# A decoder layer with self-attention, cross-attention and a quantised feed-forward part: causal mask of the score maxima added by VectorE, weight maximum by a TensorE transpose, maxima in two halves, loop written out, calls reordered

## What was changed

The identity matmul of the causal mask goes from `scores`; `maxima` adds the mask to the scores in PSUM and takes the negated minimum in one VectorE instruction for each of the two query tiles. The maxima of heads 0 to 7 and 8 to 15 are split, transposed, copied and sent on separately. The largest weight over the partitions is found by a TensorE transpose of a broadcast column and a VectorE reduction. The two padding-mask matmuls of a score tile become one. The loop over elements is written out. Calls in all five streams are reordered; of that the part in TensorE's `step` is shown.

```diff
-                with eng.Fori(2, NB - 2) as i:
+                for i in range(2, NB - 2):
                     step(i, i - 1, i + 1, i + 2)
...
-            def quantiser(n):
-                pool.wait_ge(wmax_ok[n], 1)
-                pool.partition_all_reduce(wmax[:, n, 1:2], wmax[:, n, 0:1], P, RMAX).then_inc(wmax_all[n], 1)
...
+            def spread_largest(n):
+                pe.wait_ge(wmax_ok[n], 1)
...
+                pe.transpose(bank[:, 7, 0:P], wmax[:, n, 0:1].broadcast_to([P, P]), ident[:]).then_inc(wmax_ps[n], 1)
...
             def scale(n, k):
-                dve.wait_ge(wmax_all[n], 1)
+                dve.wait_ge(wmax_ps[n], 1)
+                dve.tensor_reduce(wmax[:, n, 1:2], bank[:, 7, 0:P], AX_X, ALU.max).then_inc(wstep[n], 1)
+                dve.wait_ge(wstep[n], 1)
...
             def scores(a, g, rotated):
-                for bk in banks:
-                    pe.matmul(bank[:, bk, P:3 * P], ident_bf[:], causal_qk[:].rearrange("p a n -> p (a n)"),
-                              start=True, stop=False, skip_group_check=True)
                 for q in (1, 0):
                     for p in range(2):
...
                         mm = pe.matmul(halves(banks[p])[:, 1 - q, 0:keys_q], q_stack[rows, g, q * P:(q + 1) * P],
-                                       k_stack[rows, g, 0:keys_q], start=False, stop=(q == 0), skip_group_check=True)
+                                       k_stack[rows, g, 0:keys_q], start=(q == 1), stop=(q == 0), skip_group_check=True)
...
             def maxima(a, h):
-                dve.tensor_reduce(mneg[:, :, h % 2, h // 2], bank[:, h % 3, 0:3 * P].rearrange("p (c n) -> p c n", n=P),
-                                  AX_X, ALU.max, negate=True).then_inc(s_max, 1)
+                held = bank[:, score_bank(h), 0:3 * P]
+                for row, (at, bias) in enumerate(((slice(0, 2 * P), causal_qk[:].rearrange("p a n -> p (a n)")),
+                                                  (slice(2 * P, 3 * P), causal_qk[:, 1]))):
+                    last = dve.tensor_tensor_reduce(out=held[:, at], in0=held[:, at], in1=bias, scale=-1.0, scalar=HUGE,
+                                                    op0=ALU.add, op1=ALU.min,
+                                                    accum_out=mneg[:, row, h % 2, h // 2:h // 2 + 1])
+                last.then_inc(s_max, 1)
...
-            def split_max(a):
-                dve.tensor_tensor(mneg[:, 1], mneg[:, 0], mneg[:, 1], ALU.min).then_inc(m_split, 1)
+            def split_max(a, half):
+                dve.tensor_copy(mneg_s[:, half, :, :, 0, :], mneg[:, :, :, part]).then_inc(m_split, 1)
+                low(mneg_s[:, half, :, :, 1, :], mneg[:, :, :, part], mneg_s[:, half, :, :, 0, :], m_split)
...
             def scores2(b, g):
-                    for q in range(QT):
-                        pe.matmul(dst[:, q, 0:PAIR], ident_bf[:], mask_bf[:, q].rearrange("p a s -> p (a s)"),
-                                  start=(q == 0), stop=False, skip_group_check=True)
+                    pe.matmul(dst[:, :, 0:PAIR], ident_bf[:], mask_bf[:].rearrange("p q a s -> p q (a s)"),
+                              start=True, stop=False, skip_group_check=True)
...
             def step(a, b, n, m):
                 scores2(b, 0)
+                if A:
+                    scores(a, 0, rotated)
                 queries(b, 2)
                 if A:
-                    scores(a, 0, rotated)
+                    scores(a, 1, rotated)
                 queries(b, 3)
                 if A:
-                    scores(a, 1, rotated)
+                    scores(a, 2, rotated)
                 scores2(b, 1)
                 transpose2(b, 0)
                 if A:
-                    scores(a, 2, rotated)
+                    scores(a, 3, rotated)
                 weigh2(b, 0)
...
                 weigh2(b, 1)
                 if A:
+                    transpose_max(a, 0)
                     scores(a, 5, rotated)
...
-                if A:
-                    transpose_max(a)
                 weigh2(b, 3)
+                if A:
+                    transpose_max(a, 1)
+                    shifted(a, 0)
                 output2(b, 3)
```

More of the change, by code:

```diff
@@ L35 @@
 NEG = -float(2.0 ** 100)
+HUGE = 3.0e38
 LORA_SCALE = 2.0
@@ L215, in decoder_layer, with score_bank, shifted_bank @@
         y_ps, y_ok, y_st = sem("y_ps"), sem("y_ok"), sem("y_st")
-        def shifted_banks(a, g):
-            ring = (0,) if isinstance(a, int) and a == 0 else (0, 5)
-            return len(ring), ring[g % len(ring)]
+        def score_bank(h):
+            return (h if h < 10 else h + 1) % 3
+        MAX_BANKS = (1, 2)
+        def shifted_bank(a, g):
+            if a == 0 or g < 3:
+                return 0, 1
+            return (5, 2) if g % 2 else (0, 2)
         def elements(first, step, drain):
@@ L337, in residual_input, with shifts @@
                 sp.dma_start(x_res[:], x[a].rearrange("(q p) d -> p q d", p=P)).then_inc(xres_ld, 16)
-            def shifts(a):
-                sp.wait_ge(mT_ok, a + 1)
+            def shifts(a, half):
+                sp.wait_ge(mT_ok, 2 * a + half + 1)
                 sp.sem_inc(waited_sp, 1)
+                part = slice(half * HH // 2, (half + 1) * HH // 2)
                 for p in range(2):
-                    sp.dma_start(q_stack[64 * p + STK:64 * p + SX, :, :].bitcast(F32),
-                                 mnegT[p * H:(p + 1) * H, :].bitcast(F32)).then_inc(shift_ld, 16)
+                    sp.dma_start(q_stack[64 * p + STK:64 * p + SX, part, :].bitcast(F32),
+                                 mnegT[32 * half + p * HH:32 * half + (p + 1) * HH, :].bitcast(F32)).then_inc(shift_ld[half], 16)
             def context(b):
@@ L391, in first @@
                 store_keys(4)
-                weight(WO2_W)
[L393 to L397, removed]
+                store_keys(5)
+                biases()
+                shifts(0, 0)
+                store_keys(6)
+                store_keys(7)
+                weight(WQ_W)
+                shifts(0, 1)
+                weight(WO2_W)
                 store_rotated(1)
@@ L407, in first @@
                 context_values(1)
-                shifts(1)
+                shifts(1, 0)
+                shifts(1, 1)
                 stacks(2, 0)
@@ L421, in step @@
                 if A:
-                    shifts(a)
+                    shifts(a, 0)
+                    shifts(a, 1)
                     context(a)
@@ L440, in _ @@
                                pattern=[[-1, P]], channel_multiplier=1).then_inc(const_ok, 1)
-            pool.affine_select(out=causal_qk[:], in_=causal_qk[:], compare_op=ALU.is_ge, fill=NEG, base=0,
-                               pattern=[[0, 2], [-1, P]], channel_multiplier=1).then_inc(const_ok, 1)
+            pool.affine_select(out=causal_qk[:, 1], in_=causal_qk[:, 1], compare_op=ALU.is_ge, fill=NEG, base=0,
+                               pattern=[[-1, P]], channel_multiplier=1).then_inc(const_ok, 1)
             pool.wait_ge(const_ok, 2)
@@ L729, in scores, with transpose_max @@
                         mm = pe.matmul(halves(banks[p])[:, 1 - q, 0:keys_q], q_stack[rows, g, q * P:(q + 1) * P],
-                                       k_stack[rows, g, 0:keys_q], start=False, stop=(q == 0), skip_group_check=True)
+                                       k_stack[rows, g, 0:keys_q], start=(q == 1), stop=(q == 0), skip_group_check=True)
                 mm.then_inc(s_ps, 1)
-            def transpose_max(a):
-                pe.wait_ge(m_split, 3 * a + 3)
+            def transpose_max(a, half):
+                pe.wait_ge(m_split, 4 * a + 2 * half + 2)
                 for q in range(QT):
-                    mm = pe.transpose(bank[0:32, 0, q * P:(q + 1) * P],
-                                      mneg_s[:, 1 - q].rearrange("p a c h -> p (a c h)").bitcast(F32), ident[:])
+                    mm = pe.transpose(bank[0:H, MAX_BANKS[half], q * P:(q + 1) * P],
+                                      mneg_s[:, half, 1 - q].rearrange("p a c h -> p (a c h)").bitcast(F32), ident[:])
                 mm.then_inc(mT_ps, 1)
             def shifted(a, g):
+                if g % 4 == 0:
+                    pe.wait_ge(shift_ld[g // 4], 16 * 2 * (a + 1))
                 if g == 0:
[L743 to L746, removed]
+                    pe.wait_ge(s_max, H * a + H)
+                bk, back = shifted_bank(a, g)
+                if g >= back and (a == 0 or g != 3):
+                    pe.wait_ge(p_ok, HH * a + g + 1 - back)
                 for k in (1, 0):
@@ L928, in first @@
                 project_v(0)
+                transpose_a(1)
                 keys(0)
-                transpose_a(1)
+                project(1, 0)
                 keys(1)
-                project(1, 0)
+                spread_largest(1)
                 keys(2)
@@ L1017, in first @@
                 shifted(1, 6)
+                weigh(1, 1)
                 shifted(1, 7)
+                weigh(1, 2)
```

(163 more changed lines are left out.)

170 lines of the change are left out of this document (87 added, 83 removed).

## What the kernel has to compute

```python
def attention(X):                                  # causal self-attention, head width 16, rotary positions
    Qr, Kr = rope(X @ W_q.T), rope(X @ W_k.T)
    scores = einsum('bhqd,bhkd->bhqk', Qr, Kr) * 16 ** -0.5
    scores = where(causal, finfo.min, scores)      # keys behind the query only
    return heads(softmax(scores) @ (X @ W_v.T)) @ W_o.T

def fake_quant_weight(w):
    scale = max(abs(w)) / 127.                     # one maximum over the whole weight
    return clip(round(w / scale), -128, 127) * scale

def qat_lora_linear(x, W, b, A, B):
    return x @ fake_quant_weight(W).T + b + 2.0 * (x @ A.T) @ B.T

x = x + attention(layernorm(x))
x = x + cross_attention(layernorm(x), ctx, mask)   # head width 64, 77 keys, padding mask
x = x + qat_lora_linear(gelu(qat_lora_linear(layernorm(x), W_fc, ...)), W_proj, ...)
```

## Where the time went without the edit

| | before |
|---|---|
| time, median of 3 | 662.79 us |
| span of the profiled execution | 664.2 us |
| TensorE (PE) busy | 562.3 us, 85% |
| VectorE (DVE) busy | 375.4 us, 57% |
| ScalarE (ACT) busy | 292.4 us, 44% |
| GpSimd (POOL) busy | 192.2 us, 29% |
| share of the chain that ended last: PE, idle ("issue"), DVE, POOL, ACT | 60%, 10%, 10%, 9%, 7% |
| first `partition_all_reduce` on GpSimd | starts at 47.6 us, 0.377 us |

### Profiler output for the unedited kernel

One profiled execution on the slowest core, in us unless ns is written; L12 is line 12 of the kernel. 1 busy time (PEld: TensorE's weight loads), 2 busy tenths in 40 slices (PEclk: granted clock), 3 DMA queues, 4 the chain that ended last, 5 costly groups with the idle time before them and its releaser, 6 DMA issues.

```text
span 664.2 us, 12377 instructions
## 1 busy us (share of the span) xinstructions
PE 562.3 (85%) x4700; PEld 467.2 (70%) x4700; DVE 375.4 (57%) x727; ACT 292.4 (44%) x442; POOL 192.2 (29%) x286
## 2 busy tenths in 40 slices
PE   3397878878899799979997999899998979798756
PEld 3385657656877598758975897669876967597646
DVE  3556238946677357743785278626862567335522
ACT  1423543345443563437434644265435533472423
POOL 3313633116442324223422333051414012321210
PEclk9698899996999799978999799959996999888978
DMA  7791573113030313032112302040204100100000
GB/s 259 224 287 50 191 201 60 42 64 98 21 106 1 91 49 111 0 85 51 64 47 57 79 33 78 16 120 16 81 1 112 43 17 1 42 1 17 1 0 17
DMA packets 47108, 47.01 MB, mean 71 GB/s; under 512 B 14640, under 2 KB 42944, under 8 KB 47072
## 3 DMA queue, kind: packets, MB, share of 16 engines
q1 hardware_dynamic: 45568, 41.57, 22.4%
q0 software_dynamic: 1504, 4.95, 2.1%
HBM read 30.71 MB, written 15.53 MB: 70 GB/s over the span
## 4 chain that ended last, share of the span: by engine, by line
PE 60%; issue 10%; DVE 10%; POOL 9%; ACT 7%; DMA 2%; SPq 0%; DVEq 0%; POOLq 0%; ACTq 0%
PE banks L619 10%; PE banks L621 9%; PE banks L620 9%; PE banks L906 6%; PE banks L850 5%; PE banks L861 4%; PE banks L763 3%; PE banks L750 3%; POOL work L501 2%; DVE c_lo L1535 2%; POOL rs_b L497 2%; PE banks L729 2%; PE banks L802 2%; ACT probs L1215 1%; PE banks L890 1%
## 5 line engine op out<-in xcount | busy, mean ns | idle before, releaser
L501 POOL TENSOR_TENSOR work<-work,rc 128x616 f32<-128x616 f32 x32 | 38.9, 1215 | 146.0 <-DVE rc L1662 146.0
L512 POOL TENSOR_SCALAR_AFFINE_SELECT probs<-probs 128x256 f32<-128x256 f32 x128 | 51.5, 435 | 97.7 <-ACT probs L1215 97.4
L1576 DVE TENSOR_REDUCE mneg<-banks 128x3 f32<-128x384 f32 x128 | 65.9, 548 | 9.3 <-PE banks L729 9.1
L1182 ACT ACTIVATE work<-banks 77x1024 f32<-77x1024 f32 x32 | 32.7, 1022 | 76.1 <-PE banks L850 76.1
L1215 ACT ACTIVATE probs<-banks 128x768 f32<-128x768 f32 x64 | 48.4, 809 | 39.1 <-PE banks L750 32.2
L619 PE MATMUL banks<-k_hi,q_hi 128*128 128x256 f32 (+1 forms) x160 | 52.3, 327 | 10.7 <-DVE q_lo L1454 10.7
L1535 DVE TENSOR_TENSOR q_lo<-work,q_hi 128x512 fp32r<-128x512 f32 x32 | 23.5, 738 | 49.2 <-ACT q_hi L1182 49.2
L619 PE MATMUL banks<-wo_hi,c_hi 128*128 128x256 f32 x128 | 40.2, 314 | 12.5 <-DVE c_lo L1535 11.9
L850 PE MATMUL banks<-ident,work 128*77 128x128 f32 x256 | 34.6, 279 | 15.0 <-POOL work L501 7.6
L750 PE MATMUL banks<-q_stack,k_stack 50*128 50x128 f32 (+1 forms) x256 | 36.3, 393 | 12.2 <-ACT probs L1215 9.9
L621 PE MATMUL banks<-k_hi,q_lo 128*128 128x256 f32 (+1 forms) x160 | 46.3, 289 | 0.0
(11 more groups left out here) (180 smaller groups left out, 1690.1 us busy)
## 6 DMA issues: line engine op xcount, KB each, us to landing
rot_dram<-rot_s_hi SPq DMA_DIRECT2D x16, 256.0 KB, 2.1
rot_dram<-rot_s_lo SPq DMA_DIRECT2D x16, 256.0 KB, 2.1
q_stack<-rot_dram SPq DMA_DIRECT2D x32, 128.0 KB, 2.7
k_stack<-rot_dram SPq DMA_DIRECT2D x32, 128.0 KB, 3.2
k_raw<-k_dram SPq DMA_DIRECT2D x16, 154.0 KB, 3.3
v<-v_dram SPq DMA_DIRECT2D x8, 308.0 KB
x_in<-in_x SPq DMA_DIRECT2D x8, 256.0 KB, 2.8
q_stack<-rot_dram SPq DMA_DIRECT2D x32, 64.0 KB, 2.9
```

The source lines that it names most:

```text
L501: pool.tensor_tensor(sc2[g % 2], sc2[g % 2], rc2[:, g % 2].rearrange("p g a -> p g a ()").broadcast_to([P, 4, 2, S2]), ALU.mult).then_inc( ...
L512: last = pool.affine_select(out=diagonal, in_=diagonal, compare_op=ALU.is_ge, fill=0.0, base=0, pattern=[[0, 2], [1, P]], channel_multipli ...
L1182: act.activation(dst, src, ACT.Copy).then_inc(done, 1)
L1576: dve.tensor_reduce(mneg[:, :, h % 2, h // 2], bank[:, h % 3, 0:3 * P].rearrange("p (c n) -> p c n", n=P), AX_X, ALU.max, negate=True).the ...
```

## Forecast, written ahead of the run

The prediction took TensorE to bound the repeated step. From 662.8 us it took 12 us for the mask matmuls and 13 us for prologue, earlier maxima and call order, giving about 638 us, between 620 and 653.

## Measured

Faster: a run takes 2.5% less time than it did.

The changed kernel takes 646.3 us (median of four runs, 644.99 to 650.37) against 664.2 us for the kernel before beside it: a ratio of 0.9745, with a 95% interval of 0.9695 to 0.9796.

A forecast was written before the change was run, and what follows sets the result against it.

The forecast's parts named there:

- TensorE bounds the step, and the mask matmuls lie on its path: Repeated step: TensorE busy 85% of the span, 60% of the wait chain; 16 mask matmuls per element at 273 ns on it.
- 2.2 to 4.4 us of matmuls per element, two thirds kept, 12 us in all: Repeated step: removing the mask matmuls frees this TensorE time; 2 us kept in each of six overlapped elements.
- The half microsecond counted for the merged padding mask: Cross-attention: merging eight pairs of mask matmuls frees perhaps another 0.5 us of TensorE per element.
- VectorE pays 2.5 to 5.6 us per element: Maxima: two masked passes take 0.70 us per head, up to 0.9, against 0.55; VectorE is idle 43% of the time.
- The forecast's line: VectorE's maxima: a fixed part of about 150 ns plus 1.04 ns per element fits the rows of 549 and 690 ns.
- the 1.2 us with which the kernel was to become slower: Added VectorE passes near 1.2 us per head before each softmax lengthen elements by 3 us: about 674 us; slower 0.07.
- The GpSimd reduction holds up the prologue, 10 us: Prologue: idle pieces of 6.03 and 7.00 us around the first GpSimd maximum delay the second rotation; the transpose saves 10 us.
- 3 us for halves and order of calls: Earlier maxima and the new order of calls were counted as a gain of 3 us.
- Writing the loop out gives nothing: Loop over elements: no gain, since step spacing was 69.9 us looped and 71.1 us for the next one outside.

## Review

### Why the prediction was right in the sum and wrong in its terms

The forecast was 638 us with a range of 620 to 653; 646.3 us were measured. Faster was right, and the time lies in the range, but partly by luck: the 10 us counted for the prologue did not come, and the new arrangement, counted at 3 us, was worth about 8.

The main cause of the outcome is in two parts of similar size, each measured on its own: the mask's matmuls have left TensorE, and the work is arranged anew. With the causal mask moved to VectorE and nothing else changed the kernel took 0.987 of the time before (0.9758 to 0.9983), 8.6 us less; with everything else changed and the mask left on TensorE it took 0.9874 (0.9809 to 0.994), 8.4 us less. The product, 0.9746, is the 0.9745 of the whole change. The intervals are 7 and 4 us to either side, so the agreement is closer than the evidence, and the parts may differ by several us. In the profiles, 15.6 us apart at the same mean granted clock (0.907 and 0.908), the six steps in which elements overlap are 17.1 us shorter, the prologue 1.75 us shorter and the tail 3.2 us longer.

*TensorE bounds the step, and the mask matmuls lie on its path:* right. In the first step at which both profiles can be laid side by side TensorE's busy time fell by 3.4 us, the step by 3.4 us, and its idle time stayed at 5.89 us. Much of that is clock, 0.93 before and 0.95 after: among the steps at 0.93 the difference is 1.0 to 1.3 us.

*2.2 to 4.4 us of matmuls per element, two thirds kept, 12 us in all:* both figures were too high. With the mask moved alone TensorE's busy time in a step at 0.93 fell by 1.7 us, 0.11 us for each of 16 matmuls, and the step by 0.9 us. With the matmuls put back into the changed kernel the busy time rose by 1.8 to 2.1 us and the step by 0.6 to 1.4 us. The record's 273 ns is thus mostly time in which the next matmul already runs, and even its half was a little too much; about half of the saving was kept, as TensorE's waits grew. Over the whole kernel the moved mask gave 8.6 us. The half microsecond counted for the merged padding mask does not show: with the causal mask left on TensorE and all else changed, TensorE was busy 64.28 us in a step at 0.93, against 63.95 to 64.18 us before.

*VectorE pays 2.5 to 5.6 us per element:* 1.9 us were measured, between the changed kernel with the mask on both engines and the one with the mask on TensorE alone, which differ in the pass of the maxima and in the small instructions that split them (44.78 and 42.83 us busy per step). The forecast's line gives 682 ns for the row of 690, which changes nothing here. A masked head takes about 0.6 us from start to start (192.44 to 193.03 us for one of them), not 0.7 to 0.9, and far from the 1.2 us with which the kernel was to become slower: the two passes and the reads of their accumulators overlap. The Trainium skill ("VectorE: DVE Perf Modes", section "Two Vector instructions with no wait between them") says that an operation which also writes its accumulator is two instructions; the trace agrees, with 256 accumulator reads of 142 ns beside 256 passes. In the old order of calls TensorE did wait longer with the masked passes: its idle time grew from 5.9 to 6.7 us per step, and its waits for the maxima from 2.6 to 4.5 us over the kernel.

*The GpSimd reduction holds up the prologue, 10 us:* this step failed. With that reduction alone replaced, the rotation behind it began 12.9 us earlier, and the kernel took 0.9968 (0.9924 to 1.0013) of the time before, 5 us less at the most. The idle pieces stood on the chain that was followed back from the end, but the work behind them had slack; of TensorE's waits only 2.4 us hung on them. In the changed kernel another wait has come up besides (start us, us, instruction, idle time ahead of it):

```profile
110.88 0.69 PE L745 MATMUL banks<-k_stack,q_stack 48*128 48x256 f32 x4 [5.38 <-DMA k_stack<-rot_dram]
```

TensorE stands 5.4 us at 105 us for the stacked keys of the second element, since the first score group is now called ahead of cross-attention's scores and a query group that stood in front of it. In the kernel before the same group began at 110.11 us, without a wait. The prologue's granted clock is also lower, 0.88 instead of 0.91. That this wait costs the prologue its gain is read from the trace; no run took it away.

*3 us for halves and order of calls:* too small. The new arrangement, with the transposed weight maximum, the merged padding mask and the written-out loop, is worth 8.4 us. Its order does not pay by itself: the step's new order with maxima in one part took 1.0387 of the time before, since TensorE then waited 25.2 us for the transfer of the maxima. At equal clock the arrangement shortens a step by only some 0.5 us (69.39 against 69.84 us at 0.93). Whole runs at the same mean clock differ by 4 to 7 us, so a higher clock (0.914 against 0.909 over the compared runs) is not the main part of the gain; where the rest of it lies was not found. How much comes from the transposed maximum, the padding mask, the halves or the prologue's order was not separated.

*Writing the loop out gives nothing:* neither shown nor refuted. With the loop put back the ratio was 0.9716 (0.9613 to 0.9818) beside 0.9745, so no loss shows; but its runs had a higher clock. At 0.915 two of them took 649.3 and 650.5 us, where the written-out kernel took 647.0 us at 0.911 and 645.6 us at 0.918, and at 0.93 a looped step was 0.1 to 0.6 us longer than a written-out one. The spacings of the kernel before that the forecast rested on could not tell: the 71.1 us taken for a step outside the loop are the last looped step (570 matmuls, as in the three ahead of it), at a clock of 0.88; the first step outside took 70.3 us with 542 matmuls.

### What to carry to other kernels

On an engine that is busy nine tenths of a step, work taken away shortens the step, but by less than its records say: here a matmul recorded at 273 ns took 0.11 to 0.13 us of TensorE's busy time, and about half of that came off the step, because the waits grew. An idle piece on a chain followed back from the end is an upper bound on a gain; look for who else waits at the same time before it is counted. In this kernel a dependent product called earlier, without its data split, only waited for the transfer. Where the granted clock changes from step to step and from run to run, compare at the same clock before an effect of a microsecond is believed.

### What the runs showed of the hardware

TensorE's granted clock, full in most of a step, falls once in each of the two steps shown here, and a step's time follows the clock. The same looped step of the kernel with only the mask moved took 68.94 us at a mean of 0.93, 67.37 at 0.95 and 65.68 at 0.97. Inside a step of the kernel before, in stretches of 5 us, the fall comes after the stretch in which TensorE had been least busy so far, 3.46 of 5 us. Full speed, 2.4 GHz, reads 1.00; the lowest reading, 0.50 (433 to 443 us in the same kernel), is the lower level, 1.2 GHz:

```profile
283.64:288.64 5.00, 3.46 (x38) 2.62 (x37) 2.39 (x8) 1.99 (x3) 0.00 (x0) 1.00 0.01 4
288.64:293.64 5.00, 4.08 (x25) 3.44 (x25) 2.77 (x10) 1.57 (x3) 0.59 (x2) 0.66 0.55 123
293.64:298.64 5.00, 4.14 (x32) 2.40 (x32) 1.51 (x3) 2.49 (x4) 3.12 (x8) 0.68 0.49 142
298.64:303.64 5.00, 5.00 (x40) 3.72 (x39) 0.42 (x1) 3.47 (x6) 2.03 (x6) 0.64 0.13 29
303.64:308.64 5.00, 5.00 (x64) 4.33 (x63) 1.34 (x3) 4.92 (x8) 2.99 (x6) 1.00 0.64 154
```

In the changed kernel's first step the fall is shorter:

```profile
212.05:217.05 5.00, 4.25 (x43) 2.91 (x41) 2.32 (x12) 1.96 (x4) 0.77 (x2) 1.00 0.02 5
217.05:222.05 5.00, 3.04 (x22) 2.11 (x20) 2.44 (x8) 2.55 (x4) 3.08 (x8) 0.72 0.81 173
222.05:227.05 5.00, 5.00 (x49) 2.90 (x47) 1.75 (x4) 2.75 (x6) 2.04 (x5) 0.60 0.66 116
227.05:232.05 5.00, 5.00 (x61) 4.33 (x62) 0.57 (x1) 4.94 (x8) 2.88 (x6) 1.00 0.43 120
```

The Trainium skill ("TensorE: Matmul & The Clock Gate", section "Part 1: The HAM clock gate") has the clock go to half, 1.2 instead of 2.4 GHz, after idle time and come back under sustained work; both traces agree in that order of events. The fall comes right behind or in the least busy stretch of the step up to it (3.46 and 3.04 of 5 us), and the full clock comes back behind a stretch in which TensorE was busy all the time. That the new arrangement itself keeps the clock higher is not shown: the means of the compared runs, 0.914 against 0.909, lie closer together than the runs of one kernel, which spread from 0.892 to 0.914.

GpSimd's cross-partition maximum of 0.38 us stood between idle pieces of 6.03 and 7.07 us in which the profile shows nothing that it waited for; without it the next rotation began 0.47 us after the last one's work.
